# Attention sums moved to the projection's layout by transfers inside SBUF in a decoder kernel

### Which function is being tuned?

```python
att = jnp.einsum('bhqd,bhkd->bhqk', q, k) * scale
att = jnp.where(causal[None, None], att, -jnp.inf)
y = jnp.einsum('bhqk,bhkd->bhqd', jax.nn.softmax(att, axis=-1), v)
...
attc = jnp.einsum('bhqd,bhkd->bhqk', qc, kc) * scale
y = y + jnp.einsum('bhqk,bhkd->bhqd', jax.nn.softmax(attc, axis=-1), vc)
y = y.transpose(0, 2, 1, 3).reshape(x.shape[0], T, C)
return y @ Wp + bp
```

### Which lines change?

The transposes of the kept sums, and those of `y_s`, are gone with their copies. SP moves each pair's kept sums by eight transfers from SBUF to SBUF: two sequence parts times two heads, each 16 rows of sums, and one row of denominators written 16 times. They land in `big_b`, features on partitions, as the projection reads them. Division runs over the sums of four pairs at once, as a reciprocal of 128x1024, a product of 128x1024 and an addition of 128x512: after pair 3, at the eighth exponential step of pair 4, with the reciprocal on DVE and the rest on POOL; after pair 7 all on DVE. All of `qf2` and `qf3` now stands ahead of the projection, and `x2T`, the transposes of the layer norm's result, stands between the halves of `kf1`. The load of the first expert tile moves into the attention block. Core of the diff:

```diff
-    ("qf2", "A", 2, ()), ("yT", "A", 3, ()), ("proj0", "D", 0, ()), ("proj1", "D", 0, ()), ("qf3", "A", 1, ()),
-    ("kf0", "A", 2, ("qf2",)), ("kf1", "A", 3, ("yT",)), ("x2T", "A", 0, ("proj0", "proj1")), ("gate", "D", 2, ("kf0",)),
-    ("kf2", "A", 1, ("qf3",)), ("rank", "D", 0, ("x2T",)), ("kf3", "A", 3, ("kf1",))]
+    ("qf2", "A", 2, ()), ("qf3", "A", 1, ()), ("proj0", "D", 0, ()), ("proj1", "D", 0, ()),
+    ("kf0", "A", 2, ("qf2",)), ("x2T", "A", 0, ("proj0", "proj1")), ("kf1", "A", 3, ()), ("gate", "D", 2, ("kf0",)),
+    ("rank", "D", 0, ("x2T",)), ("kf2", "A", 1, ("qf3",)), ("kf3", "A", 3, ("kf1",))]
...
-PARTS = {"v": 2, "qf0": 2, "qf1": 2, "qf2": 2, "qf3": 2, "kf2": 2}
+PARTS = {"v": 2, "qf0": 2, "qf1": 2, "qf2": 2, "qf3": 2, "kf1": 2, "kf2": 2}
...
-                turns.append(("turn", m // NU, 0))
...
-    return order + [("part", "qf2", 0)] + turns + [("part", "qf2", 1)]
+    return order + [("part", "qf2", 0), ("part", "qf2", 1)]
...
+HALF_DONE = (PAIRS // 2, NSELF + 4)
...
-        yT_s = g_s[:, :, 0:T]
+        yT_s = psum01.rearrange("p (k t) -> p k t", k=KC)
+        y_own, y_cross = [big_b[:, 2 * LR:3 * LR].rearrange("p (f w c t) -> p w f c t", f=2, w=2, c=2)[:, w] for w in range(2)]
+        y_parts = yT_s.rearrange("p k (c f t) -> p k f c t", c=2, f=2)
+        sums, dens = big_b[:, 2 * LR:3 * LR], big_b[:, 3 * LR:4 * LR]
...
+        Z_DMA = 2 * 2 * HB * 16
...
+            def move_sums(b, p):
+
+                sp.wait_ge(s_keep, cur(b, PAIRS, p + 1))
+                sp.sem_inc(s_pace, 1)
+                if p == 0:
+                    sp.wait_ge(s_near, (b + 1) * NEAR)
+                    sp.sem_inc(s_pace, 1)
+                if p == PAIRS // 2:
+                    sp.wait_ge(s_ys, b * 2 + 1)
+                    sp.sem_inc(s_pace, 1)
+                for f in range(2):
+                    for a in range(HB):
+                        row, at = (f * HB + a) * ZW, (p % (PAIRS // 2)) * HB * XD + a * XD
+                        for to, frm in ((sums, zk[row:row + XD]), (dens, zk[row + XD:row + VW])):
+                            frm = frm.rearrange("p w t -> p (w t)")
+                            if to is dens:
+                                frm = frm.unsqueeze(1).broadcast_to([1, XD, T])
+                            sp.dma_start(to[at:at + XD, f * T:(f + 1) * T], frm).then_inc(s_zm, 16)
 
...
+                    if p >= SLOTS:
+                        move_sums(b, p - SLOTS)
+                for p in range(PAIRS - SLOTS, PAIRS):
+                    move_sums(b, p)
...
-            sp.wait_ge(s_ys, PAIRS * (nb + 1))
...
+            sp.wait_ge(s_moved, nb * (NT * 16) + 16)
+            load_tile(sp, xs, 0, xin0, s_in0)
...
-                def results(p):
-
-                    pool.wait_ge(s_rec, b * (PAIRS - 1) + (p + 1))
+                def first_results():
+
+                    pool.wait_ge(s_rec, b + 1)
                     pool.sem_inc(s_past, 1)
-                    nc.gpsimd.tensor_tensor(yn[:], zt[:, :, 0:XD], rec[:].unsqueeze(2).broadcast_to([P, 2 * NT * HB, XD]),
-                                            ALU.mult).then_inc(s_yn, 1)
-                    pool.wait_ge(s_yn, b * (PAIRS - 1) + (p + 1))
+                    nc.gpsimd.tensor_tensor(sums, sums, dens, ALU.mult).then_inc(s_yn, 1)
+                    pool.wait_ge(s_yn, b + 1)
                     pool.sem_inc(s_past, 1)
-                    rows = sums_of()
-                    nc.gpsimd.tensor_tensor(y_s[:, :, p * HB * XD:(p + 1) * HB * XD], rows[:, 0], rows[:, 1],
-                                            ALU.add).then_inc(s_ys, 1)
+                    nc.gpsimd.tensor_tensor(y_parts[:, 0], y_own, y_cross, ALU.add).then_inc(s_ys, 1)
 
                 for kind, p, n in ORDER:
                     if kind == "exp" and n < NSELF:
                         cut(p, n)
-                    elif kind == "turn" and p < PAIRS - 1:
-                        results(p)
+                    elif kind == "exp" and (p, n) == HALF_DONE:
+                        first_results()
...
-            def turn_results(b, p):
-
-                pb = ring_slot(b, ("turn", p, 0))
-                pe.wait_ge(s_keep, cur(b, PAIRS, p + 1))
-                for w in range(2):
-                    for c in range(2):
-                        col = (w * 2 + c) * P
-                        last = tr(pb[:, col:col + P], zk[:, w, c * P:(c + 1) * P], ident[:])
-                last.then_inc(s_ring, 1)
...
-                pe.wait_ge(s_ys, cur(b, PAIRS, PAIRS))
-                job(b, "yT", turn(y_s))
+                pe.wait_ge(s_red, cur(b, NRED, NRED))
                 part(b, "qf3", 0, qfeat(3))
-                job(b, "proj0", rows(yT_s, wp_s, (0, 1)), act="yT")
+                pe.wait_ge(s_keep, cur(b, PAIRS, PAIRS))
+                part(b, "qf3", 1, qfeat(3))
+                pe.wait_ge(s_ys, (b + 1) * 2)
+                job(b, "proj0", rows(yT_s, wp_s, (0, 1)))
                 job(b, "proj1", rows(yT_s, wp_s, (2, 3)))
-                part(b, "qf3", 1, qfeat(3))
                 job(b, "kf0", kfeat(0))
-                job(b, "kf1", kfeat(1))
+                part(b, "kf1", 0, kfeat(1))
                 pe.wait_ge(s_ln, cur(b, 2, 2))
                 job(b, "x2T", turn(x1))
-                part(b, "kf2", 0, kfeat(2))
+                part(b, "kf1", 1, kfeat(1))
...
-                part(b, "kf2", 1, kfeat(2))
+                part(b, "kf2", 0, kfeat(2))
...
+                part(b, "kf2", 1, kfeat(2))
...
-                    if p:
-                        act.wait_ge(s_ring, cur(b, NRING, RING_AT["turn", p - 1, 0] + 1))
+                    act.wait_ge(s_zm, cur(b, PAIRS * Z_DMA, p * Z_DMA))
                     nc.scalar.activation(zk[:].rearrange("p w t -> p (w t)"), zbank, ACT.Copy).then_inc(s_keep, 1)
-
-                def turned(p):
-
-                    s = RING_AT["turn", p, 0]
-                    act.wait_ge(s_ring, cur(b, NRING, s + 1))
-                    act.wait_ge(s_ys, cur(b, PAIRS, p))
-                    tv = mbank[PLACE["turn", p, 0]].rearrange("p (n d) -> p n d", d=ZW)
-                    nc.scalar.activation(zt[:], tv[:, :, 0:VW], ACT.Copy).then_inc(s_zt, 1)
...
-                t = full("yT")
-                nc.scalar.activation(yT_s, t[:].rearrange("p (c t) -> p c t", c=KC), ACT.Copy).then_inc(s_act, 1)
...
-                dve.wait_ge(s_sent, b + 1)
+                dve.wait_ge(s_moved, b * (NT * 16) + 16)
...
-                def reciprocals(p):
-
-                    dve.wait_ge(s_zt, cur(b, PAIRS - 1, p + 1))
-                    v.reciprocal(rec[:], zt[:, :, XD]).then_inc(s_rec, 1)
-
-                def last_results():
-
-                    p = PAIRS - 1
-                    s = RING_AT["turn", p, 0]
-                    dve.wait_ge(s_ys, cur(b, PAIRS, p))
-                    dve.wait_ge(s_ring, cur(b, NRING, s + 1))
-                    tv = mbank[PLACE["turn", p, 0]].rearrange("p (n d) -> p n d", d=ZW)
-                    step(v.reciprocal(rec[:], tv[:, :, XD]))
-                    v.tensor_tensor(yn[:], tv[:, :, 0:XD], rec[:].unsqueeze(2).broadcast_to([P, 2 * NT * HB, XD]),
-                                    ALU.mult).then_inc(s_red, 1)
-                    dve.wait_ge(s_red, cur(b, NRED, RED_AT["turn", p, 0]))
-                    rows = sums_of()
-                    v.tensor_tensor(y_s[:, :, p * HB * XD:(p + 1) * HB * XD], rows[:, 0], rows[:, 1], ALU.add).then_inc(s_ys, 1)
-                    dve.wait_ge(s_ys, cur(b, PAIRS, p + 1))
-
-                for kind, p, n in DVE_ORDER:
+                for kind, p, n in ORDER:
                     if kind == "max":
                         reduce(p, n)
-                    elif kind == "turn" and p == PAIRS - 1:
-                        last_results()
-                    elif kind == "turn":
-                        reciprocals(p)
+                    elif kind == "exp" and (p, n) == HALF_DONE:
+                        dve.wait_ge(s_zm, cur(b, PAIRS * Z_DMA, PAIRS // 2 * Z_DMA))
+                        v.reciprocal(dens, dens).then_inc(s_rec, 1)
+                dve.wait_ge(s_zm, cur(b, PAIRS * Z_DMA, PAIRS * Z_DMA))
+                step(v.reciprocal(dens, dens))
+                step(v.tensor_tensor(sums, sums, dens, ALU.mult))
+                v.tensor_tensor(y_parts[:, 1], y_own, y_cross, ALU.add).then_inc(s_ys, 1)
...
-            pe.wait_ge(s_w2, W2_DMA)
...
+                pe.wait_ge(s_w2, W2_DMA)
```

More of the change, by code:

```diff
@@ L147, in heads_order @@
     order += take(MAXES + AHEAD - sum(count for _, _, count in FIRST_PARTS))
-    turns, late = [], []
+    late = []
     steps = PAIRS * NU
@@ L152, in heads_order @@
         late = []
-        if turns:
-            order.append(turns.pop())
         for m in weighed:
@@ L172, in heads_order @@
     assert not maxima
-    return order + [("part", "qf2", 0)] + turns + [("part", "qf2", 1)]
+    return order + [("part", "qf2", 0), ("part", "qf2", 1)]
 ORDER = heads_order()
[L180 to L191, removed]
```

(63 more changed lines are left out.)

### Where does the old version spend its time?

The page is one execution under the profiler, slowest core; times in us unless marked ns, Lnnn a source line. Parts: engine busy times, 40 slices in busy tenths (PEclk is TensorE's granted clock), DMA queues, the critical chain, the costliest instruction groups (busy, mean ns, idle before and its releaser), DMA issues. The chain is left out here.

```text
span 2251.5 us, 49978 instructions
## 1 busy us (share of the span) xinstructions
PE 2121.0 (94%) x15522; PEld 1292.2 (57%) x15523; DVE 1363.4 (61%) x3897; ACT 1116.9 (50%) x1696; POOL 438.9 (19%) x676
## 2 busy tenths in 40 slices
PE   8999999999999999999999999999999999799998
PEld 4555564556455545455555545564546454499997
DVE  2588348835784478545873578348844685354554
ACT  1267526762576247722773367525762477233332
POOL 1211131112211221122112211131112211122222
PEclk9999999999999999999999999999999999899999
DMA  7460137112711272027301550136112720755553
GB/s 238 175 226 32 39 138 262 43 38 100 281 62 39 99 254 89 25 58 268 131 2 49 195 206 32 39 133 246 62 39 100 251 92 2 241 185 174 181 182 110
DMA packets 137243, 288.06 MB, mean 128 GB/s; under 512 B 21902, under 2 KB 52111, under 8 KB 134832
## 3 DMA queue, kind: packets, MB, share of 16 engines
q1 hardware_dynamic: 133600, 276.67, 36.3%
q0 software_dynamic: 3408, 8.41, 1.0%
HBM read 193.89 MB, written 85.76 MB: 124 GB/s over the span
## 5 line engine op out<-in xcount | busy, mean ns | idle before, releaser
L1304 ACT ACTIVATE es<-ps 128x1024 f32<-128x1024 f32 (+1 forms) x704 | 663.6, 984 | 226.5 <-PE ps L896 97.6
L1518 DVE TENSOR_REDUCE craw<-ps 128x1 f32<-128x512 f32 x1024 | 636.4, 684 | 109.5 <-PE ps L854 105.3
L854 PE MATMUL ps<-hk,hq 64*128 64x512 f32 x1024 | 373.6, 461 | 31.7 <-DMA hq<-scr_qc 12.1
L854 PEld LDWEIGHTS ps<-hk,hq 64*128 64x128 f32 x1024 | 167.4, 185 | 232.8 <-DVE craw L1518 153.1
L1514 DVE CUSTOM_DVE_ANT_0 ps<-ps,causal 128x512 f32<-128x512 f32 (+3 forms) x512 | 235.4, 520 | 74.2 <-PE ps L851 74.2
L927 PE MATMUL ps<-es,vca 128*17 128x256 f32 x4096 | 276.7, 382 | 1.6 <-ACT es L1304 1.6
L896 PE MATMUL ps<-hq,kd 64*128 64x512 f32 x768 | 223.8, 442 | 3.0 <-ACT es L1304 3.0
L742 POOL TENSOR_SCALAR_AFFINE_SELECT es<-es 128x256 f32<-128x256 f32 x256 | 99.0, 406 | 641.0 <-ACT es L1304 641.0
L1837 ACT ACTIVATE hT<-ph,b1s 128x128 f32<-128x128 f32 x312 | 89.2, 369 | 182.3 <-PE ph L1800 182.3
L927 PEld LDWEIGHTS ps<-es,vca 128*17 128x17 f32 x4096 | 93.8, 96 | 100.0 <-issue 30.9
L947 PE MATMUL ps<-xT_s,wqf 128*128 128x512 f32 x288 | 148.8, 646 | 0.0
(11 more groups left out here) (217 smaller groups left out, 3002.8 us busy)
## 6 DMA issues: line engine op xcount, KB each, us to landing
w1s<-in_w1T SPq DMA_DIRECT2D x39, 1024.0 KB, 5.2
hk<-scr_kc SPq DMA_DIRECT2D x64, 512.0 KB, 5.9
kd<-scr_kd SPq DMA_DIRECT2D x64, 384.0 KB, 8.2
scr_kc<-staged SPq DMA_DIRECT2D x16, 1024.0 KB, 4.3
scr_qc<-staged SPq DMA_DIRECT2D x32, 512.0 KB, 5.2
scr_q<-staged SPq DMA_DIRECT2D x32, 512.0 KB, 6.1
hq<-scr_qc SPq DMA_DIRECT2D x56, 256.0 KB, 6.1
hq<-scr_q SPq DMA_DIRECT2D x56, 256.0 KB, 4.4
```

The lines of the kernel that those rows point to most:

```text
L854: last = mm(pb, hq[i][at, T + t * P:T + (t + 1) * P], hk[i][at, T + half * BANK:T + (half + 1) * BANK], start=True, stop=True)
L1304: nc.scalar.activation(es[:, k % ERING, :].rearrange("p (a c) -> p a c", a=HB)[:, :, 0:w], eslot[k % 2][:].rearrange("p (a c) -> p a c", a ...
L1518: last = v.reduce_max(craw[p % 2][:, t, a:a + 1, 1 + half], pb, AX.X)
```

### What were the times without the change?

| what | value |
|---|---|
| time, median of 3 executions | 2238.08 us (2234.36 to 2253.11) |
| the profiled execution: its time, its span | 2253.2 us, 2251.5 us |
| PE busy, granted clock | 2121.0 us (94%), 0.987 |
| DVE busy | 1363.4 us (61%) |
| ACT busy | 1116.9 us (50%) |
| POOL busy | 438.9 us (19%) |
| 1850 to 1880 us, inside the pairs: PE, DVE, ACT busy | 28.51, 25.17, 22.52 us of 30 |
| one wait of PE for the first expert tile | 15.5 us |

### What was predicted before the run?

PE was taken to bound the pairs, and the path from last kept sums through division and projection to layer norm the stretch between sequences. Sum: 2238 - 38 + 54 + 31 - 3 = 2282 us, range 2252 to 2312.

### Did it help?

Slower: a run takes 5.0% more time than it did.

| | before | after |
|---|---|---|
| time, median of 4 executions | 2239.36 us (2234.36 to 2253.11) | 2352.28 us (2348.26 to 2359.42) |
| profiled execution, span | 2251.5 us | 2346.8 us |
| PE busy, granted clock | 2121.0 us, 0.987 | 2091.7 us, 0.966 |
| DVE busy | 1363.4 us | 1476.9 us |
| ACT busy | 1116.9 us | 1092.0 us |

The change made the kernel slower by 5%: the ratio is 1.0504, with a 95% interval of 1.0454 to 1.0554. That is 113 us, or 14 us for each of the 8 sequences. The profiled execution of the kernel before is the longest of its four (2253.1 us), so the two spans differ by 95 us only.

The account below looks back on a forecast made before the run.

Parts of the forecast that it names:

- two additions of DVE work on PE's path: Longer path from last kept sums to layer norm, 54 us in all, and the reciprocal among the maxima, 31 us.
- The middle reciprocal: Among the score maxima inside the pairs: 6.7 us on DVE stops the maxima; PE loses some 4 us per sequence, 31 us.
- three PSUM banks: At the reciprocal among the maxima: three banks hold about 2.7 us of PE's work, so they cover part of the stop.
- The path behind the last pair: From last kept sums to layer norm: projection starts near 1925.5 after 1911.9; 6.8 us more per sequence, 54 us in all.
- The moves: Between last kept sums and division: eight issues of 0.35 to 0.6 us, last landing 4.5 to 6.3 us after, say 4.7.
- The division: Before the projection, on DVE: reciprocal of 128x1024 6.7 us, product 1.3 us, addition of half the columns about 0.7.
- The low clock: Where PE stands idle: named as a way to a worse time, idle time lowering PE's clock; no size given.
- The savings: Inside the pairs: 56 groups of four transposes of kept sums removed, worth 38 us, all on PE's path.
- The first expert tile: At the expert stage: its earlier load gives back perhaps 3 us of a wait of 15.5.
- The waits at the layer norm and at the routing: Between sequences, behind the projection: 0.5 us more at the layer norm for each sequence; no term for the routing.

### Why was the prediction wrong?

The prediction had the direction and the places right, slower by two additions of DVE work on PE's path, but said 2282 us (2252 to 2312), an increase of 44, where 2352 us and an increase of 113 were measured.

**The main cause.** In each of the 8 sequences the change puts two reciprocals of 128x1024, 6.55 us each on VectorE, where TensorE's in-order stream has to wait for them: one among the score maxima in the middle of the head pairs, one between the last kept sums and the projection. With the first moved to where VectorE was idle, and the second cut to 16 of 1024 columns, the kernel took 2237.9 us, 0.998 of the kernel before (0.996 to 1.000), with all new transfers in place. Each stop was also followed by some microseconds at TensorE's low clock: in the last sequence the granted clock was 0.61 and 0.62 of full speed over the first stretches of 5 us in which it worked again.

**The middle reciprocal: this step failed.** The prediction let three PSUM banks take 2.7 us of the stop, so that TensorE would lose 4 us for each sequence, 31 us in all (8 times 4 is 32). The trace shows TensorE stopping within 0.7 us of the reciprocal's start and standing still for 6.5 to 7 us; the ring was nearly full when it began. With this reciprocal alone moved behind the last maximum the kernel took 65.6 us less; added alone to the kernel before it cost 69.9 us. That is 8.2 to 8.7 us for each sequence instead of 4. A reciprocal of 6.55 us plus 1.7 to 2.2 us that go with the low clock makes that up.

**The path behind the last pair: its moves were put too short.** The prediction put the start of the projection 13.6 us behind the last kept sums (the moment when ScalarE has copied them to SBUF); in the last sequence it starts 16.0 us behind. The division (reciprocal, product and addition) was sized right: 8.7 us predicted, 8.6 measured. The moves, eight transfers inside SBUF that SyncE (SP) issues, were put at 4.7 us and took 7.4, from 1998.3 to 2005.8: an issue costs 0.59 us on SP where 0.35 to 0.6 was assumed with a sum near the short end, and the last transfer lands 2.96 us after its issue starts, not 2.1. The row that the prediction read, four issues in 2.44 us, already gives 0.61 for each, and no reason was given for going under it. Cutting the reciprocal on this path to 16 columns gave back 54.2 us, 6.8 us for each sequence.

**The low clock was named only as a risk, and not priced.** It should have had a term. Behind TensorE's wait for the divided sums, 9.5 us for each sequence, the projection's matmuls took 545 ns on average instead of 379, so that the projection cost 18.0 us more in all. With 8.6 us of repeated products put into each wait these matmuls took 386 ns, and the kernel's median was 14.2 us lower although TensorE had 69 us more to do.

**The savings: a little more than predicted.** 38 us were expected from the transposes that are gone from inside the pairs, which are the stretch of a sequence from its first score product for a maximum to the last kept sums. With the middle reciprocal moved out of them, and also with both reciprocals out of the way, the pairs took 144.3 us where the undisturbed ones before took 149.7: 5.4 us for each sequence, 43 in all. This is won in the pairs and lost again between the sequences, where even then the wait for the moves (25.7 us in all), the slow projection and two small waits remain, so that the kernel is only level with the kernel before. The first expert tile, loaded earlier, gave back 5.4 us where 3 were expected.

**The sum.** By stage, the change takes 43 us from the pairs, and the middle reciprocal puts 64 us into them (152.3 us for each sequence with it, 144.3 without), where 38 and 31 were predicted. The stretches between sequences and the one to the expert stage are 93 us longer (seven times 12.2, from 84.5 to 96.7 us, and 7.4, from 43.4 to 50.8), where 51 were predicted (54 less 3). That is 114 us, beside 113 between the two medians; the miss of 70 us is 33 in the middle and 42 behind the last pair, less 5 of savings.

For each sequence, from the first feature product behind the last pair to the first key features took 11.7 us before and takes 22.5 after in the last sequence, 10.8 more where 6.3 were predicted: 2.7 us of that gap are the moves and 2.3 the low clock, less half a microsecond elsewhere. That is 36 of the 42 us. The waits at the layer norm and at the routing add 1.7 us for each sequence where 0.5 was predicted, 10 us more; the first expert tile gives 2.4 back.

The kernel before had a loss of its own that is nearly gone after: four of its eight sequences, in the profiled execution, have a wait of 2.3 to 2.5 us for loaded queries, and their pairs took 153 to 156 us instead of 149.7. After the change the longest such wait is 1.5 us. They add some 20 us to that execution, the longest of its four, which is why the two profiled spans are only 95 us apart; how many of them the other executions had is not shown.

### What carries over to other kernels?

Merging many small reciprocals into one large one saves nothing if it is computed on values that were copied sixteen times, and it turns short operations that slip between others into one long one (here 64 reciprocals of 0.25 us, 16 us in all, became 16 of 6.55 us, 105 us); ask what the engine with an in-order stream does in those microseconds, and look for a place where the slow engine is idle (here 25 us behind the last maximum). A ring of buffers covers a stop only by what is free in it at that moment, which the trace shows by how soon the consumer reads each buffer after it is written, and not by its size. When a change makes TensorE stand still for some microseconds, add the slow matmuls behind the stop to the sum, at the duration that rows at the low clock show.

### What did the runs show of the hardware that was not expected?

- Work that nobody needs was free: with 8.6 us of repeated products in each wait of 9.5 us, TensorE did 69 us more, and the kernel's median was 0.6% lower (intervals overlap). The granted clock of the profiled execution went from 0.966 to 0.981.
- Waits of 3.2 us for each sequence were still followed by slow projections: 496, 510 and 554 ns for a matmul in the three kernels that had them. With waits of 1.5 us it was 386, with none 379.
- In the kernel before a wait of 2.48 us for loaded queries, with TensorE busy for 2.71 of the 5 us up to 1055, was followed by a granted clock of 0.50 in two stretches of 5 us with hardly any wait (length, then busy time and count of PE, PEld, DVE, ACT, POOL, granted clock, DMA share, GB/s):

```profile
1055.00:1060.00 5.00, 4.81 (x8) 1.85 (x8) 1.29 (x2) 0.17 (x1) 0.00 (x0) 0.50 1.03 394
1060.00:1065.00 5.00, 5.00 (x8) 1.65 (x8) 1.89 (x3) 2.00 (x5) 0.00 (x0) 0.50 1.04 380
```

- A transfer that writes 16 rows from SBUF to SBUF costs SP 0.59 us to issue (512 to 1741 ns, median 589), so that eight in a row take 4.9 us, and the last starts 4.35 us after the first. The last one of the last sequence landed 2.96 us after its issue started; over all 512 the median was 2.5 us. The eight issues, in the timeline of SP (start us, us, count last):

```profile
1998.43 4.94 SPq L615 DMA_DIRECT2D big_b<-zk  x8
```
